# Four tiles of parts, score blocks of 32 by 96, and both layer norms on ScalarE, in a layer of attention and mixture of experts

## The chip, the cores and the metric

The kernel runs on one core of a Trainium2 chip. The metric is the device time of one execution in microseconds (us). The engines are named as the profile names them: PE is TensorE, DVE VectorE, ACT ScalarE, POOL GpSimd, SP SyncE, which here only issues DMAs. PE's clock is granted at one of two levels, 1.2 or 2.4 GHz; the profile gives it as a share of the higher one.

## The reference, cut to what matters

```python
h = layernorm(x) * (1 + ca) + sa                       # 8 batches, 512 tokens, 256 columns
Q, K, V = h @ wq, h @ wk, h @ wv                       # 16 heads of 16
sc = where(mask, einsum(Qb, Kw) / 4, -inf)             # window: j > i and j <= i + 64
local = softmax(sc) @ Vw                               # of 64 queries by 128 keys
rem = softmax(GQ @ GK.T / 4, causal over 64 latents) @ GV @ r_out_w
x = x + ga * ((sigmoid(Q.gl) * local + sigmoid(Q.gr) * rem) @ w_out)
h = layernorm(x) * (1 + cb) + sb
x = x + gb * moe(h)          # top 1 of 16 experts by argmax, capacity 320, relu(h w1) w2
```

The scale, the shift and the gates ca, sa, ga, cb, sb, gb come from silu(c) @ wmod, one row per batch. A query sees itself and the 63 tokens ahead of it.

## The kernel before

The program has two parts. The first takes the 8 batches through attention and routing and scatters their tokens into the experts' slots in memory (`expert_in`); the second takes the 16 experts through their two matmuls and adds the result to the output. The diff changes the first part alone.

**Steps and slots.** Eight steps s run, one per batch, with 17 slots each; a prologue ("pro") stands before them and an epilogue ("epi") behind. In step s the kernel computes the projections of batch s + 1 (jobs "A"), the latent attention and the local attention of batch s ("C", "L"), and the output projection, second norm and routing of batch s - 1 ("D"). The table `SLOT_JOBS` says which jobs stand in which slot; each engine walks the same table in order and does its own share of each job. A job's result goes into one of three PSUM banks used in turn (`bank(job)`, line 450), so a job's matmuls wait until the reader of the job three places ahead is done. `head` adds work at the start of a slot.

**Scores twice.** For a softmax per row the kernel needs each row's maximum. Of each head, `scores_q` (line 595; an "S1 block") puts queries on the partitions: two mask matmuls (L605) of 512 columns, each with 64 output rows, then eight products (L609) of 96 rows of the stack, 64 queries and 128 keys. `take_max` (L992) on DVE reduces the block to four maxima per row. Two banks alternate, so block n waits until the maximum of block n - 2 is taken. `S1_NEXT` and `S1_NOW` place the 16 blocks of a batch: eleven in slots 10 to 16 of the step before, five in slots 0 to 2. After eight heads, `max_parts` (L1001 to L1005) splits the maxima into three bf16 parts; the job "M0" or "M1" turns them (`max_rows`, slot 15 and slot 3), DVE copies them (L1010), and SP writes them beside the stack (`max_beside_q`, L1260). `scores_k` (L638, L640; "K0" to "K15", one per slot) then puts keys on the partitions with the maxima already subtracted, and ACT takes the exponent (L806). K0 waits for M0's three DMAs, K8 for M1's. `weigh_values` (L655) multiplies four heads by the values, in slots 4, 8, 12 and 16.

**Parts and stacks.** Q and K are held as stacks of bf16 parts. For each of the jobs Q0, K0, Q1, K1 ACT writes the first part (L735), DVE the rest and the second part (L867, L870), POOL the third (L1171), and SP copies the parts to their rows with six DMAs (`fill_stack`, L1270). All of this is on SP's one queue, in this order: Q0, K0, Q1, then M1's three DMAs, then K1. There are three tiles of parts, and K1 uses that of Q0, so ACT waits at K1 for Q0's six DMAs:

```python
            parts = [sb(f"parts{i}", [P, 3, S], BF16) for i in range(3)]
            PB, PBEFORE = (0, 1, 2, 0), (3, 1, 2, 0)
                        if m == 3:
                            act.wait_ge(copied.sem, copied.at(b, len(QPART)))
```

**Norms.** `norm_stats` (L212 to L218) on DVE takes mean and variance, POOL takes the power of -0.5 (`inverse_deviation`, L230), and `norm_apply` (L224) on DVE subtracts and multiplies, 128 rows by 256 at a time, four times per batch. The first norm runs in slots 5 and 6 for batch s + 2, the second in slots 7 and 8 for batch s - 1; POOL then applies scale and shift in four instructions (`modulate`, L443 and L445), and PE turns the result in the jobs D.H0 (slot 9) and D.H1 (slot 10). After these come the routing logits D.LG (slot 11, L580), whose chain of 15 small DVE instructions starts at L949.

**hT.** In slot 0 PE turns the normed tile; ACT writes hT with scale and shift (L725), DVE its high part hT_h (L850, a cast) and the low part hT_l (L852). Q0 in slot 2 needs both.

## Time and profile before

| What | Value |
|---|---|
| time, median of 3 runs | 842.38 us (841.83 to 843.91) |
| the profiled execution's own time | 842.92 us |
| its span, first to last instruction | 841.2 us |
| PE busy | 703.4 us, 84% |
| DVE busy | 581.2 us, 69% |
| ACT busy | 343.5 us, 41% |
| POOL busy | 346.1 us, 41% |
| mean granted clock of PE | 0.934 |

In the profile, the attention part takes about the first 555 us of the span, in which PE is busy for eight or nine tenths of most slices and DVE for seven or eight. The experts take the rest, with PE at nine tenths or more. The chain that ended last, as the page gives it, lies only in the experts. An engine's idle time is listed with what ended it; it is there that the first part shows what holds it up.

### The profile page before, as it was taken

The page shows a single profiled execution, that of the slowest core. Times are in us where ns is not written, and L with a number is a line of the kernel's source. Part 1 is how long each engine was busy: PE and PEld are TensorE (multiplying, and loading weights), DVE is VectorE, ACT ScalarE, POOL GpSimd, SP SyncE. Part 2 cuts the span into 40 slices and gives each one's busy share as a digit, 9 for nine tenths or more (in the row PEclk, how much of TensorE's full clock was granted, in tenths as well). Part 3 has the DMA queues.
Part 4 walks back from the last instruction along what each step waited for, and adds up shares of the span by engine and source line. Part 5 has one row for each costly group of instructions (what it writes and reads, how often), then busy time and mean ns, then how long its engine had stood idle before and what let it go on. Part 6 is the DMA issues. An engine that isn't in the chain of part 4 may idle for free. (4 is left out here: it accounts for less than half of the span.)

```text
span 841.2 us, 20786 instructions
## 1 busy us (share of the span) xinstructions
PE 703.4 (84%) x7703; PEld 595.8 (71%) x7765; DVE 581.2 (69%) x1544; ACT 343.5 (41%) x722; POOL 346.1 (41%) x350
## 2 busy tenths in 40 slices
PE   5587897898898878898898877419999999999992
PEld 4465666666576667576677666309999999999992
DVE  7766686887978856977876856426775775775751
ACT  3213343434434333434344334115654654664540
POOL 2202124335325314324324334012576577577573
PEclk9879899999999979999998999758999999999997
DMA  8664836746045126146144241538466666666310
GB/s 207 178 184 115 240 98 184 168 134 189 33 130 162 54 78 184 38 127 171 53 114 132 83 140 54 169 101 258 162 221 205 217 209 206 221 202 204 117 59 25
DMA packets 91208, 122.48 MB, mean 146 GB/s; under 512 B 8814, under 2 KB 74953, under 8 KB 91123
## 3 DMA queue, kind: packets, MB, share of 16 engines
q1 hardware_dynamic: 84466, 103.42, 42.2%
q0 software_dynamic: 6656, 17.89, 5.7%
q8 instruction: 57, 0.93, 0.5%
q14 instruction: 29, 0.23, 0.1%
HBM read 64.31 MB, written 28.45 MB: 110 GB/s over the span
## 5 line engine op out<-in xcount | busy, mean ns | idle before, releaser
L806 ACT ACTIVATE p_t<-bank 128x512 f32<-128x512 f32 x128 | 76.2, 598 | 126.9 <-PE bank L640 126.6
L1582 DVE SCALAR_TENSOR_TENSOR h_l<-bank,h_h 128x320 fp32r<-128x320 f32 x128 | 62.5, 488 | 77.2 <-ACT h_h L1543 72.8
L992 DVE TENSOR_REDUCE nmx<-bank 128x4 f32<-128x512 f32 x128 | 83.9, 686 | 17.4 <-PE bank L609 16.6
L1171 POOL TENSOR_TENSOR parts<-rest,parts 128x512 bf16<-128x512 f32 x32 | 37.3, 1164 | 141.3 <-DVE parts L870 141.3
L1466 PE MATMUL bank<-h_h,w_h 128*128 128x320 f32 x256 | 80.7, 315 | 0.8 <-issue 0.4
L1466 PE MATMUL bank<-xt_h,w_h 128*128 128x320 f32 x256 | 80.2, 313 | 1.4 <-DVE xt_l L1577 1.4
L1466 PE MATMUL bank<-xt_l,w_h 128*128 128x320 f32 x256 | 79.9, 312 | 0.0
L1466 PE MATMUL bank<-xt_h,w_l 128*128 128x320 f32 x256 | 79.9, 312 | 0.0
L1466 PE MATMUL bank<-h_l,w_h 128*128 128x320 f32 x256 | 79.1, 309 | 0.0
L1466 PE MATMUL bank<-h_h,w_l 128*128 128x320 f32 x256 | 79.0, 309 | 0.0
L605 PE MATMUL bank<-mask_q,ident_b 128*64 128x512 bf16 x256 | 54.9, 425 | 21.8 <-DVE nmx L992 18.9
L1543 ACT ACTIVATE h_h<-bank 128x320 fp32r<-128x320 f32 x128 | 56.0, 437 | 31.4 <-PE bank L1466 31.4
L1636 POOL DMA_INDIRECT gb<-mod_rows,gate_row x48 | 59.8, 1246 | 18.9 <-issue 18.9
L1183 POOL TENSOR_TENSOR sr<-sr,rstat 128x128 f32<-128x128 f32 (+3 forms) x32 | 23.1, 722 | 105.8 <-DVE rstat L907 105.8
L640 PE MATMUL bank<-q_stack_or_weights,k_stack 99*128 99x64 bf16 x1024 | 53.1, 196 | 12.3 <-issue 9.0
L640 PEld LDWEIGHTS bank<-q_stack_or_weights,k_stack 99*128 99x128 bf16 x1024 | 49.8, 100 | 17.8 <-issue 2.8
L609 PEld LDWEIGHTS bank<-k_stack,q_stack_or_weights 96*64 96x64 bf16 x1024 | 46.6, 117 | 15.4 <-issue 3.7
L1641 POOL DMA_INDIRECT out_rows<-y_s,token x48 | 47.4, 988 | 18.8 <-issue 18.8
L609 PE MATMUL bank<-k_stack,q_stack_or_weights 96*64 96x128 bf16 x1024 | 53.6, 229 | 0.0
L1566 DVE TENSOR_TENSOR w_l<-q_stack_or_weights,w_h 128x512 fp32r<-128x512 f32 x64 | 44.0, 692 | 13.1 <-ACT w_h L1528 11.4
L1466 PEld LDWEIGHTS bank<-xt_h,w_h 128*128 128x128 f32 x256 | 48.9, 191 | 1.6 <-DVE xt_l L1577 1.6
L1466 PEld LDWEIGHTS bank<-h_h,w_h 128*128 128x128 f32 x256 | 48.0, 188 | 2.1 <-issue 1.2
(231 smaller groups left out, 1882.7 us busy)
## 6 DMA issues: line engine op xcount, KB each, us to landing
q_stack_or_weights<-in_L_ffn_w SPq DMA_DIRECT2D x32, 1024.0 KB, 7.0
q_stack_or_weights<-parts SPq DMA_DIRECT2D x96, 128.0 KB, 2.6
k_stack<-parts SPq DMA_DIRECT2D x96, 128.0 KB, 2.4
expert_in<-zero SPq DMA_DIRECT2D x10, 1030.0 KB, 11.5
residual<-expert_in SPq DMA_DIRECT2D x16, 259.0 KB
xin<-in_L_attn_x SPq DMA_DIRECT2D x8, 512.0 KB, 3.8
rows<-in_L_attn_x SPq DMA_DIRECT2D x8, 512.0 KB, 4.1
out_rows<-rows SPq DMA_DIRECT2D x8, 512.0 KB, 3.4
```

What stands on the lines that cost most here:

```text
L605: mm(r[64 * a:64 * a + 64, :], ident_b[:, 64 * a:64 * a + 64], mask_q[:, :, :], start=True, stop=False, skip_group_check=True)
L609: last = mm(r[64 * a:64 * a + 64, t * P:(t + 1) * P], q_st[p][0:KS_ROWS, h, w * W:(w + 1) * W], k_st[p][0:KS_ROWS, h * S + w * W:h * S + w ...
L640: last = mm(r[:, w * W:(w + 1) * W], k_st[p][:, h * S + w * W:h * S + w * W + 2 * W], q_st[p][:, h, w * W:(w + 1) * W], start=False, stop= ...
L806: nc.scalar.activation(p_t[slot % NPT][:, :], S2[slot % 2][:, :], ACT.Exp).then_inc(exp_ready.sem, 1)
L992: v.tensor_reduce(nmx[:, :, h], S1[n % 2][:, :].rearrange("p (t j) -> p t j", t=NT), AX_X, ALU.max, negate=True).then_inc(s1_free.sem, 1)
L1171: g.tensor_tensor(parts[PB[m]][:, 2, :], rest[m % 2][:, :], parts[PB[m]][:, 1, :], ALU.subtract).then_inc(p3_ready.sem, 1)
L1466: last = mm(dst, l, r, start=(n == 0), stop=(n == len(terms) - 1))
L1543: nc.scalar.activation(h_h[:, m, :], UP[m % NU][:, 0:CAP], ACT.Relu).then_inc(hh_ready.sem, 1)
L1566: v.tensor_tensor(w1_l[p][:, k, c], w1_f[p][:, k, c], w1_h[p][:, k, c].bitcast(F32), ALU.subtract).then_inc(w1_split.sem, 1)
L1582: v.scalar_tensor_tensor(h_l[:, m, :], UP[m % NU][:, 0:CAP], 0.0, h_h[:, m, :].bitcast(F32), ALU.max, ALU.subtract).then_inc(h_split.sem, 1)
L1636: g.indirect_dma_start(gb[p][0:n, i, :], None, mod_d.rearrange("b r d -> (b r) d"), bass.IndirectOffsetOnAxis(gate_row[p][0:n, i:i + 1], 0 ...
L1641: g.indirect_dma_start(out.rearrange("b s d -> (b s) d"), bass.IndirectOffsetOnAxis(token[p][0:SR[i], i:i + 1], 0), y_s[p][0:SR[i], i, :], ...
```

## The change

- **Score blocks.** Queries come in blocks of 32 (`QB`), each against the 96 keys it can see (`SEEN`), not 64 against 128. An S1 block is now four mask matmuls of 32 output rows and 384 columns and sixteen products of 32 queries and 96 keys. The maximum is taken over 4 times 96 columns, not 4 times 128.
- **Parts.** Four tiles, one for each of Q0, K0, Q1, K1; ACT waits for the DMAs of the batch before only.
- **Norms.** ACT applies both: `Identity` with scale 1/deviation and bias -mean/deviation, four instructions of 128 by 256 each. DVE makes -mean, POOL multiplies it by the power (a second small instruction). The two norms have statistics of their own. On ACT the first norm stands in slot 7 behind the exponent of K7, the second in slot 8 behind that of K8.
- **hT_h.** ACT writes it by a second activation from the PSUM bank; DVE's cast goes.
- **Order.** In slots 4, 8, 12 and 16 `weigh_values` stands ahead of `scores_k`. The gates' quotients move from slot 9 to slot 8 on DVE.
- **Zeroing.** The ten DMAs that clear the experts' slots copy pieces of 206 values (1280 pieces each), not 515 (512 pieces).

On PE, slot 8 of step 1: the four values' heads (L655 before, L665 after) against K8 (L638 and L640 before, L648 and L650 after), and the first jobs behind them. Before:

```order
L468 MATMUL bank<-wv_l,hT_h 128x288
L638 MATMUL bank<-mask_k,ident_b 128x512
L640 MATMUL bank<-q_stack_or_weights,k_stack 128x64 x8
L655 MATMUL bank<-p_t,v_shifted 17x64 x4
...
L655 MATMUL bank<-p_t,v_aligned 17x64 x4
L503 MATMUL bank<-hbar,wgk_s 128x64 x2
```

After:

```order
L477 MATMUL bank<-wv_l,hT_h 128x288
L665 MATMUL bank<-p_t,v_shifted 17x64 x4
...
L665 MATMUL bank<-p_t,v_aligned 17x64 x4
L648 MATMUL bank<-mask_k,ident_b 128x512
L650 MATMUL bank<-q_stack_or_weights,k_stack 128x64 x8
L512 MATMUL bank<-hbar,wgk_s 128x64 x2
```

K8 and its wait for M1's DMAs moved behind the products with the values.

On ACT, slots 7 to 9 of the same step: the exponents (L806 before, L816 after), the copies of the values' jobs V2 and V3, and the norms. Before:

```order
L806 ACTIVATE p_t<-bank 128x512
L749 ACTIVATE v_aligned<-bank 128x16x16
L751 ACTIVATE gates<-bank 128x32
L749 ACTIVATE v_aligned<-bank 128x16x16
L751 ACTIVATE gates<-bank 128x32
L806 ACTIVATE p_t<-bank 128x512
L801 ACTIVATE pv_s<-bank 128x512
```

After:

```order
L816 ACTIVATE p_t<-bank 128x512
L230 ACTIVATE xin<-xin,ln_nb,ln_rs 128x256 x4
L758 ACTIVATE v_aligned<-bank 128x16x16
L760 ACTIVATE gates<-bank 128x32
L758 ACTIVATE v_aligned<-bank 128x16x16
L760 ACTIVATE gates<-bank 128x32
L816 ACTIVATE p_t<-bank 128x512
L230 ACTIVATE rows<-rows,ln_nb,ln_rs 128x256 x4
L811 ACTIVATE pv_s<-bank 128x512
```

Eight activations were added, four behind the exponent of slot 7 and four behind that of slot 8.

On DVE, slots 6 to 8 of the same step: the rows of `norm_apply` (L224) are gone there, and the gates stand ahead of GK (L886 before, L902 after). Before:

```order
L224 TENSOR_SCALAR xin<-xin,ln_mv,ln_rs 128x256 x4
L846 COPY mod_b<-mod_t 128x4
L923 RECIPROCAL fac<-bank 128x16
...
L218 TENSOR_TENSOR ln_ve<-ln_ve,ln_mv 128x4
L224 TENSOR_SCALAR rows<-rows,ln_mv,ln_rs 128x256 x4
L886 SCALAR_TENSOR_TENSOR gk_bd<-bank,head_rows 128x512
```

After:

```order
L864 COPY mod_b<-mod_t 128x4
L939 RECIPROCAL fac<-bank 128x16
...
L224 TENSOR_TENSOR ln_ve<-ln_ve,ln_mv 128x4
L897 TENSOR_SCALAR gates<-gates 128x128
L898 RECIPROCAL gates<-gates 128x128
L902 SCALAR_TENSOR_TENSOR gk_bd<-bank,head_rows 128x512
```

The read of LT0's bank (L923 before, L939 after) now follows the statistics of the first norm with only a small copy between.

The core of the diff; names that only follow from it are left out:

```diff
...
 W = 64
+QB = 32
+SEEN = W + QB
...
 HBAR = 3
-GATES = 9
+GATES = 8
...
             ident_b = sb("ident_b", [P, P], BF16)
-            mask_q = sb("mask_q", [P, NT, P], BF16)
+            mask_q = sb("mask_q", [P, NT, SEEN], BF16)
...
             token_i = sb("token_i", [P, NT], I32)
-            zero = sb("zero", [P, ROW])
+            ZC = 206
+            zero = sb("zero", [P, ZC])
...
                 for i in parts:
-                    sp.dma_start(xs_d[i * ZERO_ROWS * P:(i + 1) * ZERO_ROWS * P, :].rearrange("(p r) d -> p r d", p=P),
-                                 zero[:, :].unsqueeze(1).to_broadcast([P, ZERO_ROWS, ROW])).then_inc(slots_zeroed, 16)
+                    block = xs_d[i * ZERO_ROWS * P:(i + 1) * ZERO_ROWS * P, :].rearrange("(p r) d -> p (r d)", p=P)
+                    n = ZERO_ROWS * ROW // ZC
+                    sp.dma_start(block.rearrange("p (n c) -> p n c", n=n),
+                                 zero[:, :].unsqueeze(1).to_broadcast([P, n, ZC])).then_inc(slots_zeroed, 16)
...
-            ln_raw = sb("ln_raw", [P, NT, 6])
-            ln_mv = sb("ln_mv", [P, NT, 2])
-            ln_ve = sb("ln_ve", [P, NT])
-            ln_rs = sb("ln_rs", [P, NT])
+            ln_raw = [sb(f"ln_raw{i}", [P, NT, 6]) for i in range(2)]
+            ln_mv = [sb(f"ln_mv{i}", [P, NT, 2]) for i in range(2)]
+            ln_ve, ln_rs, ln_nm, ln_nb = ([sb(f"{name}{i}", [P, NT]) for i in range(2)] for name in ("ln_ve", "ln_rs", "ln_nm", "ln_nb"))
+            rs_ready = [Signal(sem(f"rs_ready{i}"), 1) for i in range(2)]
...
-            def norm_stats(dve, x_, b, chain, var):
+            def norm_stats(dve, x_, b, chain, var, i):
...
                 for t in range(NT):
-                    v.bn_stats(ln_raw[:, t, :], x_[:, t, :]).then_inc(chain.sem, 1)
+                    v.bn_stats(ln_raw[i][:, t, :], x_[:, t, :]).then_inc(chain.sem, 1)
                 dve.wait_ge(chain.sem, chain.at(b, NT))
-                v.memset(ln_ve[:, :], EPS).then_inc(chain.sem, 1)
+                v.memset(ln_ve[i][:, :], EPS).then_inc(chain.sem, 1)
                 for t in range(NT):
-                    v.bn_aggr(ln_mv[:, t, :], ln_raw[:, t, :]).then_inc(chain.sem, 1)
+                    v.bn_aggr(ln_mv[i][:, t, :], ln_raw[i][:, t, :]).then_inc(chain.sem, 1)
                 dve.wait_ge(chain.sem, chain.at(b, 2 * NT + 1))
-                v.tensor_tensor(ln_ve[:, :], ln_ve[:, :], ln_mv[:, :, 1], ALU.add).then_inc(var.sem, 1)
-            def norm_apply(dve, x_, y_, b, rstd, ready, per_pair):
-                dve.wait_ge(rstd.sem, rstd.at(b, 1))
+                v.tensor_scalar(ln_nm[i][:, :], ln_mv[i][:, :, 0], -1.0, None, ALU.mult)
+                v.tensor_tensor(ln_ve[i][:, :], ln_ve[i][:, :], ln_mv[i][:, :, 1], ALU.add).then_inc(var.sem, 1)
+            def norm_apply(act, x_, y_, b, rstd, ready, per_pair, i):
+                act.wait_ge(rstd.sem, rstd.at(b, 1))
                 for t in range(NT):
-                    last = nc.vector.tensor_scalar(y_[:, t, :], x_[:, t, :], ln_mv[:, t, 0:1], ln_rs[:, t:t + 1], ALU.subtract, ALU.mult)
+                    last = nc.scalar.activation(y_[:, t, :], x_[:, t, :], ACT.Identity, bias=ln_nb[i][:, t:t + 1], scale=ln_rs[i][:, t:t + 1])
...
-            def inverse_deviation(pool, b, var, rstd):
+            def inverse_deviation(pool, b, var, rstd, i):
                 pool.wait_ge(var.sem, var.at(b, 1))
-                nc.gpsimd.tensor_tensor(ln_rs[:, :], ln_ve[:, :], neg_half[:, :], ALU.pow).then_inc(rstd.sem, 1)
+                nc.gpsimd.tensor_tensor(ln_rs[i][:, :], ln_ve[i][:, :], neg_half[:, :], ALU.pow).then_inc(rs_ready[i].sem, 1)
+                pool.wait_ge(rs_ready[i].sem, rs_ready[i].at(b, 1))
+                nc.gpsimd.tensor_tensor(ln_nb[i][:, :], ln_nm[i][:, :], ln_rs[i][:, :], ALU.mult).then_inc(rstd.sem, 1)
...
             mod_b = sb("mod_b", [P, 2, KD])
-            parts = [sb(f"parts{i}", [P, 3, S], BF16) for i in range(3)]
+            parts = [sb(f"parts{i}", [P, 3, S], BF16) for i in range(4)]
...
             for i in range(2):
-                read_by.update({f"A.T{i}": (hT_ready, i + 1), f"A.Q{i}": (rest_ready, 2 * i + 1), f"A.K{i}": (rest_ready, 2 * i + 2),
+                read_by.update({f"A.T{i}": (hTh_ready, i + 1), f"A.Q{i}": (rest_ready, 2 * i + 1), f"A.K{i}": (rest_ready, 2 * i + 2),
...
                         r = s1_bank(b, h)
-                        for a in range(2):
-                            mm(r[64 * a:64 * a + 64, :], ident_b[:, 64 * a:64 * a + 64], mask_q[:, :, :], start=True, stop=False,
+                        for a in range(P // QB):
+                            mm(r[QB * a:QB * a + QB, 0:NT * SEEN], ident_b[:, QB * a:QB * a + QB], mask_q[:, :, :], start=True, stop=False,
                                skip_group_check=True)
-                        for w in range(NB):
-                            t, a = divmod(w, 2)
-                            last = mm(r[64 * a:64 * a + 64, t * P:(t + 1) * P], q_st[p][0:KS_ROWS, h, w * W:(w + 1) * W],
-                                      k_st[p][0:KS_ROWS, h * S + w * W:h * S + w * W + 2 * W], start=False, stop=(w == NB - 1), skip_group_check=True)
+                        for w in range(S // QB):
+                            t, a = divmod(w, P // QB)
+                            last = mm(r[QB * a:QB * a + QB, t * SEEN:(t + 1) * SEEN], q_st[p][0:KS_ROWS, h, w * QB:(w + 1) * QB],
+                                      k_st[p][0:KS_ROWS, h * S + w * QB:h * S + w * QB + SEEN], start=False, stop=(w == S // QB - 1),
+                                      skip_group_check=True)
...
                             s1_jobs(s + 1, 1 - c, [j for j in later if isinstance(j, int)])
+                            if slot in (4, 8, 12, 16):
+                                weigh_values(s, c, slot // 4 - 1)
...
                                 scores_k(s, c, slot)
-                            if slot in (4, 8, 12, 16):
-                                weigh_values(s, c, slot // 4 - 1)
...
                                              scale=mod_b[:, 1, k:k + 1]).then_inc(hT_ready.sem, 1)
+                        nc.scalar.activation(hT_h[:, k, :], r[:, :], ACT.Identity, bias=mod_b[:, 0, k:k + 1],
+                                             scale=mod_b[:, 1, k:k + 1]).then_inc(hTh_ready.sem, 1)
...
                         r = full(job)
-                        copied = stack_in[PBEFORE[m]]
-                        if m == 3:
-                            act.wait_ge(copied.sem, copied.at(b, len(QPART)))
-                        elif not is0(b):
-                            act.wait_ge(copied.sem, copied.at(b - 1, len(QPART)))
-                        nc.scalar.activation(parts[PB[m]][:, 0, :], r[:, :], ACT.Copy, scale=scale).then_inc(p1_ready.sem, 1)
+                        if not is0(b):
+                            act.wait_ge(stack_in[m].sem, stack_in[m].at(b - 1, len(QPART)))
+                        nc.scalar.activation(parts[m][:, 0, :], r[:, :], ACT.Copy, scale=scale).then_inc(p1_ready.sem, 1)
...
                             nc.scalar.activation(p_t[slot % NPT][:, :], S2[slot % 2][:, :], ACT.Exp).then_inc(exp_ready.sem, 1)
+                        norms(kind, s, slot)
...
                             latent_exp(s, R_EXP[slot])
+                    def norms(kind, s, slot):
+                        b = norm_batch(kind, s, slot, NORM1 + 2)
+                        if b is not None and not is0(b):
+                            norm_apply(act, xin, xin, b, rstd1_ready, ln1_ready, 1, 0)
+                        if slot == NORM2 + 1 and kind in ("mid", "last", "epi"):
+                            norm_apply(act, x1, h2, s - 1, rstd2_ready, h2n_ready, 2, 1)
...
                         nc.scalar.activation(rows_head(wk_h.ap()), by_row(wk_f), ACT.Copy).then_inc(weights_hi, 1)
+                        norm_apply(act, xin, xin, 0, rstd1_ready, ln1_ready, 1, 0)
...
                         dve.wait_ge(x_in.sem, x_in.at(b, 1))
-                        norm_stats(dve, xin, b, ln1_chain, var1_ready)
-                    def first_norm(b):
+                        dve.wait_ge(ln1_ready.sem, ln1_ready.at(b - 1, NT))
+                        norm_stats(dve, xin, b, ln1_chain, var1_ready, 0)
+                    def shift_and_scale(b):
                         if not is0(b):
-                            norm_apply(dve, xin, xin, b, rstd1_ready, ln1_ready, 1)
-                        if not is0(b):
-                            dve.wait_ge(hT_ready.sem, hT_ready.at(b - 1, KD))
+                            dve.wait_ge(hTh_ready.sem, hTh_ready.at(b - 1, KD))
...
                     def job_T(job, b, p, k):
-                        dve.wait_ge(hT_ready.sem, hT_ready.at(b, k + 1))
-                        v.tensor_copy(hT_h[:, k, :], hT[:, k, :]).then_inc(hTh_ready.sem, 1)
...
                         dve.wait_ge(x1_ready.sem, x1_ready.at(b, 2))
-                        norm_stats(dve, x1, b, ln2_chain, var2_ready)
-                    def second_norm(b):
-                        norm_apply(dve, x1, h2, b, rstd2_ready, h2n_ready, 2)
+                        if not is0(b):
+                            dve.wait_ge(h2n_ready.sem, h2n_ready.at(b - 1, 2))
+                        norm_stats(dve, x1, b, ln2_chain, var2_ready, 1)
...
                         dve.wait_ge(s1_full.sem, s1_full.at(b, n + 1))
-                        v.tensor_reduce(nmx[:, :, h], S1[n % 2][:, :].rearrange("p (t j) -> p t j", t=NT),
+                        v.tensor_reduce(nmx[:, :, h], S1[n % 2][:, 0:NT * SEEN].rearrange("p (t j) -> p t j", t=NT),
...
                         if b is not None:
-                            first_norm(b)
+                            shift_and_scale(b)
...
                                 second_stats(s - 1)
-                            if slot == NORM2 + 1:
-                                second_norm(s - 1)
-                                if kind == "epi":
-                                    modulate(dve, v, s - 1)
+                            if slot == NORM2 + 1 and kind == "epi":
+                                modulate(dve, v, s - 1)
...
                         if b is not None and not is0(b):
-                            inverse_deviation(pool, b, var1_ready, rstd1_ready)
+                            inverse_deviation(pool, b, var1_ready, rstd1_ready, 0)
...
                         if slot == NORM2 and kind in ("mid", "last", "epi"):
-                            inverse_deviation(pool, s - 1, var2_ready, rstd2_ready)
+                            inverse_deviation(pool, s - 1, var2_ready, rstd2_ready, 1)
...
```

## Rows read from the trace of the kernel before

**Rows 1.** Windows: busy us and count by engine, clock, DMA share, GB/s

```profile
57.00:482.00 425.00, 365.12 (x5136) 282.57 (x5189) 325.57 (x905) 168.60 (x339) 144.37 (x141) 0.95 0.43 123
```

**Rows 2.** PE's waits in step 2: total, times, longest (us)

```profile
PE bank L468 <- DVE o L926: 2.1, 1, 2.1
PE bank L517 <- DVE gk_bd L886: 1.5, 1, 1.5
```

**Rows 3.** PE's timeline, step 2: start, us, instruction, wait ahead

```profile
181.76 0.47 PE L468 MATMUL bank<-hT_h,wq_h 128*128 128x512 f32 x1
...
204.48 0.66 PE L503 MATMUL bank<-hbar,wgk_s 128*128 128x64 f32 x4
...
215.33 1.85 PE L580 MATMUL bank<-gate_t,d_t 128*128 128x16 f32 x16
...
228.42 0.40 PE L462 MATMUL bank<-ident_b,mx_parts 128*128 128x128 bf16 x4 [0.58 <-DVE mx_parts L1005]
...
236.10 1.07 PE L462 MATMUL bank<-ident,xin 128*128 128x128 f32 x8
...
241.70 0.48 PE L468 MATMUL bank<-hT_h,wq_h 128*128 128x512 f32 x1
```

**Rows 4.** PE's timeline in step 6, which has no first norm

```profile
448.90 0.40 PE L640 MATMUL bank<-q_stack_or_weights,k_stack 99*128 99x64 bf16 x8 [2.09 <-DMA q_stack_or_weights<-mx_t]
...
462.09 1.85 PE L580 MATMUL bank<-gate_t,d_t 128*128 128x16 f32 x16
...
474.04 0.40 PE L462 MATMUL bank<-ident_b,mx_parts 128*128 128x128 bf16 x4 [0.43 <-DVE mx_parts L1005]
```

**Rows 5.** SP's DMA issues: step 3, then step 6

```profile
246.53 4.22 SPq L1270 DMA_DIRECT2D q_stack_or_weights<-parts  x6
...
258.67 2.08 SPq L1260 DMA_DIRECT2D q_stack_or_weights<-mx_t  x3
...
445.26 2.08 SPq L1260 DMA_DIRECT2D q_stack_or_weights<-mx_t  x3
```

**Rows 6.** PE's timeline: two S1 blocks, then the first products with values

```profile
208.98 0.41 PE L605 MATMUL bank<-mask_q,ident_b 128*64 128x512 bf16 x2
209.22 0.39 PE L609 MATMUL bank<-k_stack,q_stack_or_weights 96*64 96x128 bf16 x8
209.44 0.39 PE L605 MATMUL bank<-mask_q,ident_b 128*64 128x512 bf16 x2
...
203.46 0.25 PE L655 MATMUL bank<-p_t,v_shifted 128*17 128x64 f32 x4
...
203.58 0.29 PE L655 MATMUL bank<-p_t,v_aligned 128*17 128x64 f32 x8
```

**Rows 7.** DVE: the maxima's group, a reduction of 384, the second norm

```profile
L992 DVE TENSOR_REDUCE nmx<-bank 128x4 f32<-128x512 f32 x128 | 83.9, 686 | 17.4 <-PE bank L609 16.6
...
213.04 0.56 DVE L898 TENSOR_REDUCE rstat<-bank 128x8 f32<-128x384 f32 x1
...
204.99 2.25 DVE L224 TENSOR_SCALAR rows<-rows,ln_mv,ln_rs 128x256 f32<-128x256 f32 x4 [1.12 <-POOL ln_rs L230]
```

**Rows 8.** ACT's timeline in steps 2 and 3

```profile
236.99 1.45 ACT L725 ACTIVATE hT<-bank,mod_b 128x512 f32<-128x512 f32 x2
...
252.69 0.60 ACT L735 ACTIVATE parts<-bank 128x512 bf16<-128x512 f32 x1 [5.17 <-DMA q_stack_or_weights<-parts]
```

**Rows 9.** POOL scaling h2 in step 2; PE's H0 in step 7

```profile
205.80 1.28 POOL L443 TENSOR_TENSOR rows<-rows,mod_bc 128x512 f32<-128x512 f32 x1 [0.85 <-DVE rows L224]
...
502.66 1.12 PE L462 MATMUL bank<-ident,rows 128*128 128x128 f32 x4 [3.93 <-POOL rows L445]
```

**Rows 10.** Windows: pieces of 1 KB (fills), then of 2060 bytes (zeroing)

```profile
25.00:35.00 10.00, 6.19 (x34) 5.69 (x32) 5.81 (x19) 4.20 (x13) 2.32 (x2) 0.83 0.74 204
95.00:105.00 10.00, 9.24 (x178) 6.48 (x179) 9.59 (x26) 4.79 (x11) 2.22 (x4) 1.00 1.07 280
```

**Rows 11.** PE's timeline in the prologue

```profile
30.15 0.49 PE L468 MATMUL bank<-wv_h,hT_h 128*128 128x288 f32 x1 [3.81 <-DVE rest L867]
```

44 lines of the change are left out of this document (23 added, 21 removed).

## The prediction

> **What bounds the kernel now.** I read the windows first [rows 1]: between 57 and 482 us PE is busy for 365.1 of 425 us, DVE for 325.6, ACT for 168.6, at a clock of 0.95. So PE leads, DVE is close behind and ACT has room. The experts behind are not touched. Next come PE's waits in one full step [rows 2]: the largest two name DVE, 2.1 us ahead of the value job V3 (its bank is read by LT0, which on DVE stands behind the first norm) and 1.5 us for the latent job R1 behind the second norm. Then I cut a step by PE's timeline [rows 3] at landmarks: Q0 at 181.76, the latent keys GK at 204.48, the routing logits LG at 215.33, M0 at 228.42, the turn T at 236.10, the next Q0 at 241.70. That gives stretches of 22.7, 10.8, 13.1, 7.7 and 5.6 us, and a step of 59.9.
>
> Step 6 has no first norm, so it already shows part of the change [rows 4]. There V3 does not wait, and PE waits 2.09 us in front of K8 for M1's DMAs instead. LG to M0 takes 474.04 - 462.09 = 11.95 us there, not 13.1, since DVE comes to LG's chain without a backlog. I take these two as the sign of what is late next.
>
> **Score blocks.** An S1 block now takes 209.44 - 208.98 = 0.46 us, 0.24 for the masks and 0.22 for the products [rows 6]. Two masks of 512 columns in 0.24 us at 2.4 GHz mean that the two column halves of the array run side by side. The products with the values have outputs of 32 partitions, as the new block has: four of them start within 0.02 us (the group of four lasts 0.25 us where one lasts 0.23), and eight take 0.12 us, 0.057 for four. After the change the masks are four of 384 columns, 0.24 x 384/512 = 0.18 us if all four run side by side. The sixteen products are four groups of four: 0.057 each is the slow bound, 0.23 us in all; the pace of one column per clock, 96 columns or 0.04 us, the fast one, 0.16. The block comes to 0.34 to 0.41 us, 0.05 to 0.12 less. I take 0.10, nearer to the fast bound because the value products stream 64 columns of f32, in two records each, and these 96 of bf16. There are 16 blocks in a step.
>
> The masks and sixteen products are also twice as many instructions with their weight loads. The value products show 0.12/8 = 0.015 us per instruction, with loads; sixteen at that pace are the 0.23 above. The Trainium skill (TensorEngine Tiling (Array Packing), Instruction Overhead) says that each matmul has about 60 cycles of overhead. As a pace of the queue that would be some 0.4 us for sixteen products, as an estimate from that page, and a block of 0.58, slower than now; the rows of the value products do not agree with it as a pace.
>
> On DVE a maximum takes 686 ns over 512 elements [rows 7]; a reduction of 384 elements from a bank takes 0.56 us in the same trace. So each of 128 maxima saves 0.13 us, 2.1 us of DVE per step.
>
> **The norms leave DVE.** The second norm holds DVE for 2.25 us with 1.12 us of waiting for POOL ahead of it [rows 7]; the first is similar in its wait. Both waits and both blocks of work go, and a -mean of one small instruction comes. ACT gets eight activations. A pair of hT's, with scale and shift from memory and 512 columns, takes 1.45 us [rows 8]; half as many columns must cost less than that 0.7 each, so I take 0.5, 2 us for each norm. ACT is at 40% [rows 1] and can bear this. But it is a queue: behind the first norm stand V2's and V3's copies, whose banks are wanted only by GV and R0, over 2 us later; behind the second stands the copy of the weighed values. That cover suffices.
>
> **Four tiles of parts.** ACT's wait of 5.17 us for Q0's DMAs [rows 8] goes, and K1's parts come earlier. PE did not stand in that time: it had the output projection. K1's own DMAs gain nothing, since SP is issuing without a pause from 246.53, when Q0's parts are ready, until M1's last at 258.67 + 2.08 = 260.75 [rows 5]. What is gained is that the residual, the statistics and LT0 follow at once on DVE.
>
> **Q0 to GK: -1.8 us.** SP's row ends 19.05 us after Q0 (260.75 - 241.70) [rows 3, 5]. In step 6, where PE did wait, K8's products started 448.90 - 447.34 = 1.56 us after SP's last issue [rows 4, 5]. So K8 can't start before Q0 + 20.6, and its 0.24 brings GK to Q0 + 20.9 instead of 22.7. V3 and the values' products, now ahead of K8, fill the wait. SP's chain is what is late next, and it takes back part of V3's 2.1 us.
>
> **GK to LG: -0.6 us.** R1's 1.5 us goes, four blocks save 0.4, and a new wait comes at H0. The second norm on ACT must stand behind K8's exponent, which can't be done before about 0.5 us after K8; the first pair of tiles takes 1.0 more, and POOL's two instructions on it 1.28 + 1.18, as in the first row of [rows 9] and its like. That is 4.0 us after K8's end, which is GK's start. PE gets from GK to H0 in 2.7 us (its 4.0 in this step less R1's wait). H0 waits 1.3. The sum is -1.5 - 0.4 + 1.3.
>
> **LG to M0: -1.7 us.** DVE sets this stretch. Step 6 shows 11.95 us without a backlog; four maxima in it save 0.5, so 11.4 against 13.1.
>
> **M0 to T: -0.4 us,** four blocks.
>
> **T to Q0: +0.4 us.** ACT now writes hT twice, two more activations of 0.7, 1.4 us. DVE's two casts go, but the second one alone was on the path. Bounds are 0 and +1.4; I take +0.4, since only the last cast and a maximum (about 0.5 and 0.13) stand against the activations that DVE's low part waits for, and some of their 1.4 was covered by DVE's work on the first half.
>
> **Sum.** A full step gives -1.8 - 0.6 - 1.7 - 0.4 + 0.4 = -4.1 us; five full steps (1 to 5) -20.5. Step 6 had no first norm to lose: -0.9 in its first stretch for the values' products put into K8's wait, -1.2 for its blocks and maxima, -2.1. Step 0 has no output projection or second norm: sixteen blocks and the same reordering, -2.6. In the prologue a wait of 3.81 us for K1's parts goes [rows 11], but SP's fills and the zeroing run on at their own pace behind it; bounds 0 and -3.8, I take -1.2, near the first because SP's queue sets when K0 can start. Step 7 and the epilogue: 0, as the blocks' gain there meets a slightly longer norm. All together -26.4. The profiled execution had 842.9 us, so 816.5; it lies 0.5 above the median of the runs, so I predict 816 us.
>
> **Rivals.**
> 1. *The norm's chain is longer, and H0 becomes the bound.* Step 7, which runs ahead of its norm, shows H0 waiting 3.93 us for POOL [rows 9]. The new chain adds an activation in ACT's queue and a second small POOL instruction. If H0 waits 3.9 and not 1.3, each of steps 1 to 6 gives back 2.6: 832 us. Against it: in step 2 the statistics come earlier by the first norm's time and the four tiles.
> 2. *The products go one by one.* If the 0.22 us for eight products in [rows 6] is a pace of instructions, 0.027 each, sixteen take 0.44 and a block 0.62, which is 0.26 above my value. About ten of 16 blocks in a step are on PE's path: 2.6 us in eight steps, 837 us. The rows of the value products speak against it. It is here that the page's 60 cycles belong.
> 3. *Waits go further down.* If ACT and POOL deliver H0 in time, and the clock of 0.95 [rows 1] rises because PE stands less, 1.3 us in six steps and half of the clock's loss (0.05 of 425 us, 21 us at half pace) fall away, of which I count 4 us: 804 us.
> 4. *Slower: the zeroing holds up SP's ring.* The ten DMAs go from 512 to 1280 pieces. The windows [rows 10] show 280 GB/s at a share of 1.07 for pieces of 2060 bytes and 204 GB/s at 0.74 for 1 KB, 262 and 276 per full share, so time goes by bytes and 824 bytes should cost no more. If it went by pieces, one DMA of 1.05 MB would take 9.4 us and not 3.8. Ten add 56 us to the ring on which M0's DMAs for the next step come behind them; if a third of it falls into time in which the ring has nothing else due, 38 us stay: 854 us. It decides from about 1.3 times the present time per byte.
> 5. *Nothing arrives:* SP's row and a new wait take all, 842 us.
>
> **Chances.** Forecast 0.58, rival 1 0.14, rival 2 0.07, rival 3 0.13, rival 4 0.04, rival 5 0.04. Faster by over 0.3% (about what a measurement of this kernel can tell from no change) are the first four, 0.92; within it 0.04; slower 0.04. The range goes from 803, below rival 3, to 832, rival 1; it leaves out rivals 2, 4 and 5.
>
> **What would show it.** K8's products wait for M1's DMAs in each step, and no wait for DVE's LT0 stands at V3. H0 waits near 1.3 us for POOL in steps 1 to 6. LG to M0 is 11.4 us, a full step 55.8. S1 blocks are 0.36 us apart, maxima take 0.56 us. ACT's first parts of K1 no longer wait for a DMA. The prediction is wrong if blocks take over 0.46 us, if M0's DMAs land late after the zeroing, or if PE waits for ACT where it waited for DVE.

## The result, and the profile after

The changed kernel takes 837.86 us (median of 6 runs, 834.58 to 838.33) beside 842.98 for the kernel before on the same chip: a ratio of 0.9927, 95% interval 0.9901 to 0.9952. It is faster, but by 5 us where 26 were forecast, and 816 is 22 us below it. The profiled execution has 837.6 us, its span 835.9.

The windows of the changed kernel, first the stretch of [rows 1] and then the one that answers to the zeroing in [rows 10] (columns as there):

```profile
57.00:482.00 425.00, 365.18 (x6431) 280.30 (x6423) 290.50 (x863) 200.87 (x406) 147.76 (x153) 0.93 0.47 125
100.00:110.00 10.00, 7.81 (x194) 5.28 (x195) 6.72 (x22) 5.86 (x11) 1.87 (x2) 1.00 1.12 215
```

DVE has lost 35 us of work and ACT has gained 32, as meant. PE's clock is lower, 0.93 for 0.95. The zeroing moves 215 GB/s at a share of the DMA engines of 1.12, where the larger pieces moved 280 at 1.07.

PE's waits in step 2 (total, times, longest), which answer to [rows 2]:

```profile
PE bank L614 <- DVE nmx L1007: 2.5, 4, 1.5
PE bank L471 <- POOL rows L454: 1.9, 1, 1.9
PE bank L648 <- DMA q_stack_or_weights<-mx_t: 1.3, 1, 1.3
PE bank L471 <- DVE mx_parts L1020: 0.8, 1, 0.8
```

V3's and R1's waits are gone, and K8's wait for M1's DMAs and H0's wait for POOL stand in their place, as forecast. PE's timeline of that step at the landmarks of [rows 3], with the new H0 and two blocks:

```profile
183.94 1.07 PE L471 MATMUL bank<-ident,xin 128*128 128x128 f32 x8
...
190.06 0.47 PE L477 MATMUL bank<-hT_h,wq_h 128*128 128x512 f32 x1
...
211.20 0.64 PE L512 MATMUL bank<-hbar,wgk_s 128*128 128x64 f32 x4
...
215.55 0.97 PE L471 MATMUL bank<-ident,rows 128*128 128x128 f32 x4 [1.88 <-POOL rows L454]
...
220.69 0.35 PE L614 MATMUL bank<-mask_q,ident_b 128*32 128x384 bf16 x4
220.87 0.35 PE L618 MATMUL bank<-k_stack,q_stack_or_weights 96*32 96x96 bf16 x16
221.04 0.34 PE L614 MATMUL bank<-mask_q,ident_b 128*32 128x384 bf16 x4
...
223.02 1.85 PE L589 MATMUL bank<-gate_t,d_t 128*128 128x16 f32 x16
...
234.81 0.40 PE L471 MATMUL bank<-ident_b,mx_parts 128*128 128x128 bf16 x4 [0.81 <-DVE mx_parts L1020]
```

A block takes 221.04 - 220.69 = 0.35 us, against 0.46 in [rows 6]. The maxima's group on DVE, beside that of [rows 7]:

```profile
L1007 DVE TENSOR_REDUCE nmx<-bank 128x4 f32<-128x384 f32 x128 | 68.0, 554 | 43.7 <-PE bank L618 42.9
```

Laid beside the forecast's stretches (us; step 2 of each profile, "before" as the prediction cut it; a_norm2 and a_both are experiments below):

| stretch | before | forecast | after | a_norm2 |
|---|---|---|---|---|
| turn T to Q0 | 5.6 | 6.0 | 6.1 | 6.8 |
| Q0 to GK | 22.7 | 20.9 | 21.1 | 21.3 |
| GK to LG | 10.8 | 10.3 | 11.8 | 8.2 |
| LG to M0 | 13.1 | 11.4 | 11.8 | 11.8 |
| M0 to next T | 7.7 | 7.3 | 7.6 | 7.6 |

And the whole, cut at the first turn of steps 0, 1 and 6:

| part | before | forecast | after | a_norm2 | a_both |
|---|---|---|---|---|---|
| prologue | 57.1 | 55.9 | 60.0 | 59.3 | 56.0 |
| step 0 | 57.5 | 54.9 | 62.7 | 61.7 | 59.6 |
| steps 1 to 5 | 308.5 | 288.0 | 297.1 | 280.5 | 280.2 |
| from there to the end | 418.2 | 416.1 | 416.1 | 413.4 | 417.2 |

The profiled execution of a_norm2 took 816.6 us, 6.5 below the median of its runs (815.10 to 827.74), so its columns flatter it; that of a_both, 814.7, is within 1.1 us of its median.

The miss of 21 us has three places: 4 in the prologue, 8 in step 0, 9 in steps 1 to 5. The last of these is best seen in sums, since step 2 is not like every other step (us, steps 1 to 5 together):

| stretch | before | forecast | after |
|---|---|---|---|
| turn T to Q0 | 29.3 | 31.3 | 30.1 |
| Q0 to GK | 118.0 | 109.0 | 105.9 |
| GK to LG | 50.5 | 47.5 | 57.6 |
| LG to M0 | 66.7 | 58.2 | 63.0 |
| M0 to next T | 44.0 | 42.0 | 40.6 |

GK to LG alone is 10 us over the forecast, and LG to M0 nearly 5; the other stretches give 6 back. Three things are seen in rows.

**R1's wait was there in two steps only.** The forecast took its 1.5 us [rows 2] off each of five steps. In the kernel before it stands in steps 1 and 2, where GK to H0 takes 4.0 us; in steps 3 to 5 this takes 2.5, 3.1 and 2.5. PE's timeline before, GK and H0 of step 3:

```profile
265.65 0.73 PE L503 MATMUL bank<-hbar,wgk_s 128*128 128x64 f32 x4
268.18 0.61 PE L462 MATMUL bank<-ident,rows 128*128 128x128 f32 x4
```

**The stretch from GK to LG.** PE's windows in step 2 over this stretch and over 3.4 us of it behind H0:

```profile
211.20:223.00 11.80, 9.92 (x145) 7.02 (x142) 6.98 (x20) 6.67 (x14) 5.07 (x5) 0.86 0.51 146
215.75:219.15 3.40, 3.40 (x55) 2.32 (x54) 1.67 (x5) 0.83 (x2) 2.05 (x2) 0.50 0.69 190
```

ACT's timeline there, then POOL's:

```profile
211.40 0.60 ACT L816 ACTIVATE p_t<-bank 128x512 f32<-128x512 f32 x1 [1.39 <-PE bank L650]
211.90 2.07 ACT L230 ACTIVATE rows<-rows,ln_nb,ln_rs 128x256 f32<-128x256 f32 x4
```

```profile
208.62 1.01 POOL L236 TENSOR_TENSOR ln_rs<-ln_ve,neg_half 128x4 f32<-128x4 f32 x1 [2.73 <-DVE ln_ve L224]
209.70 0.20 POOL L238 TENSOR_TENSOR ln_nb<-ln_nm,ln_rs 128x4 f32<-128x4 f32 x1
213.06 1.18 POOL L452 TENSOR_TENSOR rows<-rows,mod_bc 128x512 f32<-128x512 f32 x1 [3.15 <-ACT rows L230]
```

The power and the bias are ready at 209.9, ACT has nothing to do from 210.01 to 211.40, and yet the norm starts at 211.90: in ACT's queue it stands behind the exponent of K8, and K8 waits for SP's row. PE reaches H0 at 213.67 and waits 1.88 us. A stretch at 1.2 GHz lies behind it. H0 to LG takes 7.47 us there. In step 3 the stretch falls between GK and H0 instead, into time in which PE would have waited; there H0 to LG is 5.93, and GK to LG is 10.28, the 10.3 of the forecast. In the other four of steps 1 to 5 it is 11.8.

**PE stops in the middle of a block.** PE's timeline near the end of step 0:

```profile
113.34 0.34 PE L618 MATMUL bank<-k_stack,q_stack_or_weights 96*32 96x96 bf16 x15
121.06 0.24 PE L618 MATMUL bank<-k_stack,q_stack_or_weights 96*32 96x96 bf16 x1 [7.38 <-issue]
```

Fifteen of sixteen products run, and the sixteenth comes 7.4 us later, for which no semaphore is named. SP began to issue the zeroing 18 us before the stop, and takes longer over it than in the kernel before (5.50 us for the same four DMAs):

```profile
95.34 9.15 SPq L187 DMA_DIRECT2D expert_in<-zero  x4
106.81 4.30 SPq L1273 DMA_DIRECT2D q_stack_or_weights<-mx_t  x3
```

The transfers between 112 and 122 us are by queue (packets, MB, share), with one of 16 KB on the queue of instructions:

```profile
q1 hardware_dynamic: 1587, 1.60, 93.3%
q8 instruction: 1, 0.02, 0.6%
```

From issue to landing a zeroing DMA takes 13.5 us at the median, for 11.5 before.

The transfer of 16 KB runs from 118.77 to 119.79 us, and PE goes on at 121.06. The queue's row of the window from 118.7 to 119.9 us, and that of the whole profile (57 such transfers before, 67 now):

```profile
q8 instruction: 1, 0.02, 5.3%
q8 instruction: 67, 1.10, 0.6%
```

It is not the only one. A second long stop stands in step 1, whose LG to M0 takes 15.8 us:

```profile
168.44 0.37 PE L650 MATMUL bank<-q_stack_or_weights,k_stack 99*128 99x64 bf16 x4 [3.57 <-issue]
```

The traces of the 17 kernels here have 64 stops of PE of over 1 us behind the prologue for which no semaphore is named. Of these, 55 end 1.1 to 1.8 us after a transfer of 16 KB on that queue has ended, though such a transfer comes only about once in 12 us. The other nine are all at K8 in step 0, at 86 to 91 us, 1.4 to 1.8 us after SP's last issue for it: they are K8's wait for M1's DMAs. So the stops in the middle of a block are PE waiting for its own instructions. One of 2.3 to 3.2 us stands in step 3 of every kernel, the one before included, where no zeroing is queued.

### The profile page after: what moved, and what is told of

Read it like the earlier page. It is cut to its first block and busy times, and to the rows that moved or that the text cites. A ratio compares the mean times of both kernels' runs of the same rounds, so it can differ in the third digit from the quotient of the medians.

```text
span 835.9 us, 23462 instructions
## 1 busy us (share of the span) xinstructions
PE 698.3 (84%) x9045; PEld 589.8 (71%) x9045; DVE 534.0 (64%) x1481; ACT 382.1 (46%) x802; POOL 350.1 (42%) x370
## 5 line engine op out<-in xcount | busy, mean ns | idle before, releaser
L816 ACT ACTIVATE p_t<-bank 128x512 f32<-128x512 f32 x128 | 76.3, 598 | 147.6 <-PE bank L650 147.5
L1007 DVE TENSOR_REDUCE nmx<-bank 128x4 f32<-128x384 f32 x128 | 68.0, 554 | 43.7 <-PE bank L618 42.9
L650 PEld LDWEIGHTS bank<-q_stack_or_weights,k_stack 99*128 99x128 bf16 x1024 | 50.6, 101 | 22.1 <-issue 7.5
L614 PE MATMUL bank<-mask_q,ident_b 128*32 128x384 bf16 x512 | 48.9, 371 | 17.2 <-DVE nmx L1007 14.5
L648 PE MATMUL bank<-mask_k,ident_b 128*128 128x512 bf16 x128 | 52.7, 411 | 9.9 <-DMA q_stack_or_weights<-mx_t 9.4
L618 PE MATMUL bank<-k_stack,q_stack_or_weights 96*32 96x96 bf16 x2048 | 49.9, 222 | 9.3 <-issue 9.3
L650 PE MATMUL bank<-q_stack_or_weights,k_stack 99*128 99x64 bf16 x1024 | 54.4, 198 | 3.6 <-issue 3.6
L1564 ACT ACTIVATE y_t<-bank 128x320 f32<-128x320 f32 x32 | 14.0, 438 | 86.4 <-PE bank L1479 86.4
L618 PEld LDWEIGHTS bank<-k_stack,q_stack_or_weights 96*32 96x32 bf16 x2048 | 42.5, 105 | 14.0 <-issue 8.1
L1579 DVE TENSOR_TENSOR w_l<-q_stack_or_weights,w_h 128x512 fp32r<-128x512 f32 x64 | 44.0, 692 | 13.0 <-ACT w_h L1541 11.4
## 6 DMA issues: line engine op xcount, KB each, us to landing
expert_in<-zero SPq DMA_DIRECT2D x10, 1030.0 KB, 13.5
```

Of the source, the lines that this page charges most:

```text
L614: mm(r[QB * a:QB * a + QB, 0:NT * SEEN], ident_b[:, QB * a:QB * a + QB], mask_q[:, :, :], start=True, stop=False, skip_group_check=True)
L618: last = mm(r[QB * a:QB * a + QB, t * SEEN:(t + 1) * SEEN], q_st[p][0:KS_ROWS, h, w * QB:(w + 1) * QB], k_st[p][0:KS_ROWS, h * S + w * QB: ...
L648: mm(r[:, :], ident_b[:, :], mask_k[:, :, :], start=True, stop=False, skip_group_check=True)
L650: last = mm(r[:, w * W:(w + 1) * W], k_st[p][:, h * S + w * W:h * S + w * W + 2 * W], q_st[p][:, h, w * W:(w + 1) * W], start=False, stop= ...
L816: nc.scalar.activation(p_t[slot % NPT][:, :], S2[slot % 2][:, :], ACT.Exp).then_inc(exp_ready.sem, 1)
L1007: v.tensor_reduce(nmx[:, :, h], S1[n % 2][:, 0:NT * SEEN].rearrange("p (t j) -> p t j", t=NT), AX_X, ALU.max, negate=True).then_inc(s1_fre ...
```

## The experiments

Each kernel was timed with the kernel before beside it; ratios are to that. It took 842.9 to 844.4 us there, so differences between two changed kernels, which are of medians, carry some 1.5 us of doubt beside their own spread. "Base" names the kernel that the edit is made on.

**a_norm2**, base the changed kernel: the second norm goes first on ACT in slot 8.

```diff
+                        if slot == NORM2 + 1:
+                            norms(kind, s, slot)
                         if slot < H:
...
                             nc.scalar.activation(p_t[slot % NPT][:, :], S2[slot % 2][:, :], ACT.Exp).then_inc(exp_ready.sem, 1)
-                        norms(kind, s, slot)
+                        if slot != NORM2 + 1:
+                            norms(kind, s, slot)
```

> The changed kernel with ScalarE's part of the second norm ahead of the exponent of K8 in slot 8, not behind it. Theory B (the second norm is held by the exponent, which waits for K8 and so for SP's row of fills; H0 pays for it, and in the half-speed stretch that follows): PE's wait for POOL ahead of H0 falls from 1.9 us to under 0.5, and where the clock's drop goes with it another 1.5 us per step go; 822 to 829 us. Rival 1 (the clock's drop falls elsewhere and H0's time goes into the next wait, as DVE sets the stretch from the logits to M0): 833 to 836 us. Rival 2 (the exponent of K8, now behind the norm, holds V3's gates or the next block of keys): 837 to 841 us.

823.12 us (ratio 0.9750, 0.9703 to 0.9797), 15 us less than the changed kernel, by the move of four instructions past one. ACT's, PE's and the windows' rows of step 2:

```profile
202.40 2.08 ACT L230 ACTIVATE rows<-rows,ln_nb,ln_rs 128x256 f32<-128x256 f32 x4
204.38 0.57 ACT L818 ACTIVATE p_t<-bank 128x512 f32<-128x512 f32 x1
```

```profile
203.84 0.64 PE L512 MATMUL bank<-hbar,wgk_s 128*128 128x64 f32 x4
...
206.14 0.60 PE L471 MATMUL bank<-ident,rows 128*128 128x128 f32 x4
```

```profile
203.84:212.02 8.18, 8.18 (x145) 6.11 (x142) 6.84 (x19) 5.36 (x12) 4.80 (x5) 1.00 0.73 210
```

The norm now fills the time in which ACT waited for K8. H0 waits for nothing here, PE is busy throughout at full clock, and GK to LG takes 8.2 us (8.2 to 9.8 in steps 1 to 5). Steps 1 to 5 take 280.5 us for 297.1 in this execution, one of the fastest of its kernel. The saved time did not go into the next wait: LG to M0 is 11.8 as before. Theory B holds, both rivals fall.

**a_h0later and a_h0early** ask whether it is the wait or the order on ACT. The first, base the changed kernel, leaves the norm where the change put it and moves PE's turns; the second, base a_norm2, puts H0 a little ahead of its data.

```diff
-    9: ["C.R1", "D.H0"],
-    10: ["C.R2", "L.LT1", "D.H1"],
-    11: ["C.R3", "D.LG"],
+    9: ["C.R1"],
+    10: ["C.R2", "L.LT1", "D.H0"],
+    11: ["C.R3", "D.H1", "D.LG"],
```

> The changed kernel (837.86 us) with the turns of the second norm's rows one slot later: D.H0 in slot 10 behind R2 and LT1, D.H1 in slot 11; ScalarE's norm stays behind K8's exponent. Theory (PE's wait at H0 and the half-speed stretch behind it are the loss): the wait of 1.9 us goes, GK to LG falls from 11.8 to 8.2 to 9.0, no half-speed stretch follows it in most steps; 820 to 828 us. Rival (it was ScalarE's order itself that cost time elsewhere, in V3's copies or the latent chain, or the later H0 and H1 hold the bank ring or the logits): 833 to 840 us.

829.23 us (0.9842, 0.9804 to 0.9880). The time is 1.2 us above what the theory gave and well below the rival's. H0 waits for nothing. GK to LG is 9.12 us in three of steps 1 to 5 and 10.6 and 10.8 in the other two, in which a half-speed stretch still falls; in the three it falls elsewhere in the step. So neither part of the theory is the whole: with the order on ACT as it was and the wait gone, 8.6 of the 15 us come back (7 by the ratios). The forecast of no half-speed stretch in most steps missed. A new wait of up to 0.8 us stands at LG for ACT's copy of H1.

> The kernel with the second norm first on ScalarE (823.1 us) with D.H0 ahead of R1 in slot 9, 0.6 us earlier than POOL can deliver its rows. If a wait of this length already brings the half-speed stretch back: GK to LG 9.8 and more in each step, 829 to 835 us. If a short wait costs only itself: at most 0.6 us per step, 823 to 828 us.

824.56 us (0.9782, 0.9742 to 0.9822). The edit is `9: ["D.H0", "C.R1"]`. POOL makes H0 wait three times, 1.3 us in all. GK to LG is 8.4 to 9.8 us. The time is in the range given for a wait that costs only itself. Of steps 1 to 5 only one (9.81) has the form that a half-speed stretch gives; whether a wait brings such a stretch on isn't settled by these two.

**b_z206** (base the kernel before) has the new zeroing alone, **a_z515** (base the changed kernel) has the old size of pieces back.

```diff
-            ZC = 206
+            ZC = 515
```

To make room for the larger tile, a_z515 and the kernels built on it, and a_oldblocks, also let small tiles of the prologue share memory (not shown); b_z206 does not need that, and has the pieces as its only edit.

> The kernel before, with one edit of the change alone: the zeroing goes out in 1280 pieces of 824 bytes per DMA and not 512 of 2060. Theory A (the small pieces are what the changed kernel pays for in the prologue and in step 0): the zeroing slows from about 300 to about 215 GB/s, each zeroing DMA lands about 2 us later than before, SP's issues of the zeroing and of M0's fills get longer, and the first turn of step 1 comes 4 to 8 us later than in the kernel before; the whole kernel 847 to 853 us, 5 to 10 above the kernel before. Rival (the loss in the prologue and step 0 comes from other parts of the change, such as its larger number of PE instructions, and the pieces are harmless): within 1.5 us of the kernel before.

846.33 us (1.0032, 1.0004 to 1.0059), 3.1 us above the kernel before, between theory and rival: the pieces do cost time, and less than was expected. Its profile has the first turn of step 1 at 121.26 us, for 114.57, and K0 waiting 3.4 us for M0's DMAs; part of that is made up later. There is no stop in the middle of a block in step 0.

> The changed kernel with the zeroing put back to pieces of 2060 bytes; room for the larger tile comes from small tiles of the prologue that share memory, all else stays. Theory A: the turn of step 1 comes 5 to 8 us earlier than in the changed kernel, the stop of 7.38 us in the middle of a projection in step 0 goes or falls under 3 us, K0 no longer waits 1.7 us for its fills; 828 to 832 us. Rival (PE's larger number of instructions makes the stops): 836 to 838 us, and the 7 us stop stays.

831.25 us (0.9876, 0.9845 to 0.9908), 6.6 us less than the changed kernel by the medians and 4 by the ratios. The first turns of steps 0 and 1 come at 56.15 and 114.16 us, for 59.97 and 122.71. The stop at the sixteenth product is still there, and shorter, so in these profiles the long stop comes where the small pieces and the larger number of instructions meet:

```profile
111.66 0.20 PE L619 MATMUL bank<-k_stack,q_stack_or_weights 96*32 96x96 bf16 x1 [2.63 <-issue]
```

**a_zlater**, base the changed kernel, leaves the size and takes step 0's four zeroing DMAs out of step 0 (`range(3, N_ZERO)` in step 1).

> The changed kernel (837.86 us) with the four zeroing DMAs of step 0 issued in step 1, ahead of its own three. Theory (PE's stops in step 0 are its instruction stream behind the queued zeroing): the stops of 1.9 and 7.4 us in step 0 fall to under 1 us each, and the first turn of step 1 comes at 112 to 116 us and not at 122.7; part of it comes back in step 1, where seven DMAs stand in the queue: 831 to 840 us for the whole. Rival (the stop belongs to the place in the program, not to the zeroing): the stop of over 5 us stays in step 0 and the first turn of step 1 at 120 or later.

845.03 us (1.0016, 0.9984 to 1.0048), above the upper end of what was expected. The first turn of step 1 is at 114.40 us, with no stop over 0.2 us in the last 20 us of step 0 (the 3.2 us at 90 us are K8's wait for M1's DMAs); step 1 takes 71.8 us for 61.2, with these rows in its second half:

```profile
159.70 0.48 PE L650 MATMUL bank<-q_stack_or_weights,k_stack 99*128 99x64 bf16 x6 [3.32 <-issue]
...
176.81 3.48 PE L548 MATMUL bank<-rout_s,rem_t 128*128 128x256 f32 x8 [4.57 <-issue]
...
185.95 0.40 PE L650 MATMUL bank<-q_stack_or_weights,k_stack 99*128 99x64 bf16 x8 [4.43 <-DMA q_stack_or_weights<-mx_t]
```

The stops follow the zeroing and not the place in the program. The first two end 1.5 and 1.4 us after a transfer of 16 KB has ended, as above; the third is K0, whose fills stand behind seven zeroing DMAs.

**a_both**, base the changed kernel with both edits.

> The changed kernel with both edits, pieces of 2060 bytes and the second norm ahead of K8's exponent. If both theories hold and the parts add: 838 less 8 less 10, 816 to 824 us. If only the pieces count: 828 to 831. If only the norm's place counts: 822 to 829.

815.75 us (0.9684, 0.9656 to 0.9712), just under the range for "both hold": 837.9 less 6.6 less 14.7 is 816.6. PE's longest waits in the prologue:

```profile
PE bank L519 <- ACT gates L761: 7.9, 1, 7.9
PE bank L472 <- DVE mx_parts L1024: 1.1, 1, 1.1
```

**The parts of the change, one at a time.** b_blocks puts the new blocks alone into the kernel before; a_oldblocks (base a_norm2) has `QB = 64` with the old mask; a_parts3, a_weigh and a_hthdve (base a_both) undo one part each:

```diff
+            parts.append(parts[0])
...
+                        if m == 3:
+                            act.wait_ge(copied.sem, copied.at(b, len(QPART)))
```

```diff
-                            if slot in (4, 8, 12, 16):
-                                weigh_values(s, c, slot // 4 - 1)
                             if slot < H:
                                 scores_k(s, c, slot)
+                            if slot in (4, 8, 12, 16):
+                                weigh_values(s, c, slot // 4 - 1)
```

```diff
+                        v.tensor_copy(hT_h[:, k, :], hT[:, k, :]).then_inc(hTh_ready.sem, 1)
```

> The kernel before with the new score blocks alone (32 queries by 96 keys, maximum over 96); norms, tiles of parts, order and zeroing stay. The forecast's terms for the blocks, taken alone: 0.1 us of PE and 0.13 us of DVE per block, sixteen of each per step, of which 0.4 arrive in each of two stretches and 0.5 to 1 where DVE sets the pace, so 1.3 to 2 us in each of seven steps: 829 to 834 us. Rival (the waits for SP's row and for the second norm's products swallow it, since PE stands there anyway): 838 to 843. Rival 2 (the doubled number of instructions costs more than the narrower blocks save): above 845.

834.95 us (0.9908, 0.9884 to 0.9932): 8.1 us from the blocks alone, more than the whole change gave.

> The changed kernel with the second norm ahead of K8's exponent (823.1 us as measured) and the score blocks put back to 64 by 128; the zeroing stays in pieces of 824 bytes. If the blocks carry what the forecast gives them once the other waits are gone, 16 blocks of 0.1 us on PE and 2.1 us of DVE per step return, of which 1.3 to 2.5 lie on the path: 832 to 840 us, and the stretch from the logits to M0 goes from 11.8 back to 12.3 or more. Rival (the blocks were hidden): under 827.

835.28 us (0.9898, 0.9866 to 0.9929): 12.2 us above a_norm2, beside 8.1 for the same edit in b_blocks. Whether the blocks are worth more once the other waits are gone isn't shown, as the runs of a_norm2 lie 12.6 us apart. LG to M0 is 11.9 to 12.2 us where 12.3 or more were expected.

> The kernel of 815.75 us (pieces of 2060 bytes, second norm first) with three tiles of parts again, K1 in Q0's tile, so ScalarE waits for Q0's six DMAs at K1. The forecast gave the tiles nothing for K1's own DMAs and let the gain come through VectorE, whose residual, statistics and LT0 follow at once. Theory: the wait of about 5 us on ScalarE is back, LT0's bank comes later, but K8 waits for SP's row anyway: 816 to 820 us. Rival (the tiles carry the stretch from Q0 to GK): 823 us or more, and V3 waits again. Rival 2 (worth nothing): 814 to 816.

823.98 us (0.9779, 0.9732 to 0.9826), 8.2 above a_both: the rival's figure, but not its path, as V3 does not wait. ACT's wait is back. In the profiles 4.5 us of the loss are in the prologue, whose end moves from 56.00 to 60.51 us, and 4 in steps 1 to 5, where H0 waits for POOL four times, 4.8 us in all:

```profile
195.58 0.60 ACT L749 ACTIVATE parts<-bank 128x512 bf16<-128x512 f32 x1 [5.62 <-DMA q_stack_or_weights<-parts]
```

> The kernel of 815.75 us with the keys' block ahead of the values' products again in slots 4, 8, 12 and 16. The forecast took 0.9 us per step for the products that fill K8's wait for SP's row. Theory: K8 waits 0.9 us longer in each of six steps, 819 to 823 us. Rival (the products wait for an exponent or the time comes back at the next block): 814.5 to 817.

828.36 us (0.9832, 0.9785 to 0.9879), 12.6 above a_both where 3 to 7 were expected. K8's waits over steps 1 to 5, a_weigh and then a_both:

```profile
PE bank L649 <- DMA q_stack_or_weights<-mx_t: 14.4, 5, 3.9
```

```profile
PE bank L649 <- DMA q_stack_or_weights<-mx_t: 8.4, 5, 2.2
```

These 6 us are the mechanism that was named, and so is K8's wait in step 0, 3.8 us for 1.2. Steps 1 to 5 also have 2.6 us more of PE's stops for instructions, and the rest isn't placed.

> The kernel of 815.75 us with the high part of hT cast by VectorE again and not written by ScalarE. The forecast put the change at +0.4 us per step in the stretch from the turn to Q0, with bounds of 0 and +1.4. If so, this kernel is 3 us faster: 812 to 814. If VectorE's casts were the slower way, 816 to 821.

815.45 us (0.9658, 0.9604 to 0.9713): no difference from a_both that can be told, and none that 3 us could be read from, as the runs lie 12 us apart. The stretch itself shows the forecast's term: T to Q0 is 5.3 to 5.4 us here in four of steps 1 to 5, where a_both has 5.8 to 6.1.

**a_spread and a_norm1**, base a_both: the seven zeroing DMAs one in every second slot (`zero_slots(sp, [3 + (slot - 8) // 2])` and its like); `NORM1 + 2` becomes `NORM1 + 8` on ACT. **a_best** has both.

> The changed kernel with both edits of the earlier run (pieces of 2060 bytes, second norm first: 815.75 us) and the seven zeroing DMAs of steps 0 and 1 issued one by one in slots 8, 10, 12 and 14, not in a row in slot 8. Theory (PE's stops in the middle of a block in step 0, which the trace puts down to no semaphore, are its own instruction stream coming in behind the queued zeroing): the stops of 3.3 and 2.3 us fall under 1 us each; 810 to 813 us. Rival (the stops have nothing to do with the queue's depth): the stops stay, 815 to 817 us. Rival 2 (the last zeroing DMA now stands ahead of M0's fills and K0 waits): 816 to 819.

813.64 us (0.9653, 0.9627 to 0.9680). The time cannot be told from a_both's. The stops are 0.84 and 2.24 us, shorter but not both under 1. Depth of the queue is not all of it.

> The same kernel of 815.75 us with ScalarE's part of the first norm moved from slot 7, where it stands ahead of V2's and V3's copies and gates, to slot 13. In the prologue PE stands 7.9 us for gates there, behind the norm, which waits for statistics. Theory: that wait goes, with it 3 to 7 us of the prologue (K0's fills or the maxima are late next), and 0.5 us in each step from the gates: 807 to 812 us. Rival (SP's queue sets when K0 starts, so the prologue keeps its length, and the steps too): 814.5 to 817 us. Rival 2 (the norm's 2 us in slot 13 hold up the copies of the latent chain): above 817.

813.95 us (0.9678, 0.9640 to 0.9716). The 7.9 us wait in the prologue is gone, and these came for it:

```profile
PE bank L649 <- DMA q_stack_or_weights<-mx_t: 3.2, 1, 3.2
PE bank L615 <- DVE nmx L1011: 3.0, 1, 3.0
PE bank L615 <- DMA k_stack<-parts: 2.6, 2, 2.1
```

The first turn of step 0 is at 56.28 us for 56.00: other waits took its place, and the prologue's largest wait was worth nothing that can be told.

> The two edits that moved little when they were made one by one (zeroing issued one DMA at a time in steps 0 and 1: 813.64 us; first norm in slot 13: 813.95 us), both on the kernel of 815.75 us. If the two gains of about 2 us are real and add: 810 to 812.5. If they are within what runs differ by: 813 to 817.

812.38 us (0.9648, 0.9603 to 0.9693). It is the fastest, 30 us below the kernel before and 25 below the changed one, but its interval overlaps a_both's, so the last 3 us aren't shown.

## Why the prediction was right or wrong

**Right: direction, most mechanisms and most durations.** The block (0.36 forecast, 0.35), the maximum (0.56, 0.55), V3's and R1's waits gone, K8 waiting for SP's row (Q0 to GK 20.9, 21.1), H0 waiting for POOL. The choice near the fast bound for the sixteen products is borne out: they take 221.04 - 220.87 = 0.17 us. By the Trainium skill (TensorEngine Tiling (Array Packing), Instruction Overhead) each matmul has about 60 cycles of overhead; one behind another that would be 0.40 us, as an estimate from that page, and as a pace of the queue the measurement decides against it. Rival 2 is out.

**Wrong: "824 bytes should cost no more".** This is one of the two steps that cost most, with GK to LG below: 12 of the 21 us are missing ahead of step 1, and rival 4 had the right place, with 0.04 of the chance. The fills of 1 KB in [rows 10] were read as proof that time goes by bytes. At the new size the trace gives 215/1.12 = 192 GB/s per full share, for 262 with the larger pieces, so 1.36 times the time per byte; rival 4 was to decide from 1.3. That is one window of step 0; of the slower DMAs not all fell on PE's path, and the loss is a fraction of rival 4's 38 us. The fills go from one on-chip tile to another and the zeroing goes to memory, so the nearest row was not the same transfer. Whether it is the route, the length of a piece or its odd size that counts, no run separates. By the Trainium skill (DMA: Bandwidth & Descriptors, Why small descriptors are slow (HBM only)) a packet carries a fixed cost of about 3 cycles beside its 32-byte beats; that would be some 7% here, (26 + 3)/824 over (65 + 3)/2060, as an estimate from that page, with the same sign and too small for the row. The price is 6.6 us in a_z515 by the medians and 3.1 in b_z206, and 8.5 and 6.7 in the profiles' first turn of step 1, part of which comes back.

**Missed: PE's instruction stream.** The sum had no term for it. PE has 9045 matmuls for 7703, and 67 transfers of 16 KB for 57 bring them in while the zeroing fills the DMA engines. Step 1's LG to M0 pays for it too: 15.8 us with a stop of 3.6 in it, for 14.4 before, where 12.7 was forecast. With the old pieces 3.1 us of stops still stand in the prologue and step 0, about what is left there against the forecast (114.16 measured, 110.8 forecast).

**Right mechanism, wrong size: GK to LG.** The term was -0.6 us a step, -3 over steps 1 to 5; measured is +7, and this 10 us is the largest miss of the sum. Three sizes were wrong in it. R1's 1.5 us was taken off five steps and stood in two, 4.5 us. H0 was given a wait of 1.3 us and GK to H0 4.0; it was 1.88 and 4.35. The working took PE to H0 in "2.7 us (its 4.0 in this step less R1's wait)", which is 2.5, as measured (213.67 - 211.20). And it priced no clock: H0 to LG costs 7.47 and not 5.93 us in four of five steps, 6 us in all. Against these stands H0 to LG at full clock, about 0.5 us a step shorter than forecast. The working even said that the norm "must stand behind K8's exponent". That was taken for a necessity. It is only the place in ACT's queue, and a_norm2 shows what it was worth: 15 us. Rival 1 (a wait of 3.9) was too large in the wait and right in its place.

**Signs that came.** The prediction named as signs of being wrong that M0's DMAs land late after the zeroing, and that PE waits for ACT where it waited for DVE. At the end of the prologue K0 waits 1.7 us for M0's DMAs, and earlier in it PE waits 7.8 us for the gates, which ACT has behind the first norm: the cover that "suffices" did not hold there, though a_norm1 shows that it cost nothing that can be told.

**Sizes of other terms.** LG to M0 gave 1.3 us and not 1.7 in steps 2 to 5 (11.8 us each); in step 6 it is the forecast's 11.4. The tiles of parts were said to gain nothing for K1's DMAs, with 1.2 us in the prologue; a_parts3 says 8.2, of which 4.5 in the prologue, just over the bound of 3.8 from which the forecast kept away. T to Q0 was forecast at +0.4; a_hthdve shows 0.3 to 0.8 in four of five steps, too little to be seen in the whole. The values' products ahead of K8 were worth 12.6 us and not 5.4.

**A forecast of another kernel.** a_both meets 816 by its time, but not by the forecast's terms: steps 1 to 5 take 7.8 us less than forecast (GK to LG 8.2 to 9.8 and not 10.3), step 0 4.7 more and the rest 1 more.

## What to carry to other kernels

When work moves to an engine with room, write down its place in that engine's queue: what stands ahead of it, and what that waits for. An idle engine can still be late, and here four instructions moved past one were worth three times the whole change. A wait that one step shows is not yet a wait of every step: count it in each before multiplying. A byte that is saved in a tile can be paid in the transfer that reads it: compare a new size of pieces with rows of the same route (from where to where), and count the engine's own instructions among the transfers that queue behind a burst. Price a wait by undoing it and not by its length: 7.9 us in the prologue were worth nothing that can be told, and 1.9 us at H0 in five steps, 9.7 in all of steps 1 to 6, were worth 15.

## What the runs showed of the hardware

- Sixteen products with outputs of 32 partitions and 96 bf16 columns start within 0.17 us, 0.011 us each, with their weight loads.
- In one window of 10 us each, zeroing in pieces of 824 bytes took 1.36 times the engine time per byte of zeroing in pieces of 2060 (192 against 262 GB/s per full share).
- PE can stand for up to 7.4 us in the middle of a run of equal matmuls, with no semaphore to wait for. Such stops end 1.1 to 1.8 us after a transfer of 16 KB on the queue of instructions has ended (all 55 of over 1 us that are not K8's wait), they are longest behind a burst of DMAs, and moving the burst moves them.
- ACT with scale and bias from memory took 2.07 us for four tiles of 256 columns, 0.52 each, where 512 columns take 0.6 to 0.7: half the columns saved a fifth of the time.
- Half-speed stretches of 3.4 us lay behind H0's wait in the changed kernel. With the wait gone there was none in a_norm2 between 126 and 259 us. But H0's wait of 1.88 us in step 1 of a_z515 has no half-speed stretch behind it (H0 to LG 5.93 us). What brings them on isn't settled here.
